# The last FFN pass by tiles, with its residual copied to PSUM, and two sums of the pass in front on GpSimd

## The diff under test

The value product of pass 7 is made tile by tile, with a signal for each. Tiles 0 and 2 land in `ps_c` as before, tiles 1 and 3 in `ps_d`. The tanh of pass 7 is made by halves. ScalarE copies the residual of that sequence into the PSUM tensor that pass 6's values have left (`keep_last`), and DVE's last sums read it from there and write `res` (`add_last`). Both sums of pass 6 go to GpSimd, behind a wait for the low part `act_l` of pass 7; before, DVE made the first. At the start, DVE makes `1 - mu` behind the first normalized tiles and not ahead of them.

```diff
 ACT_LOW_BY = ["dve", "dve", "dve", "dve", "dve", "dve", "dve", "dve"]
-ADD_BY = ["dve", "dve", "pool", "pool", "pool", "dve", "dve", "pool", "dve", "dve", "dve", "dve", "dve", "pool", "dve", "dve", "dve"]
+ADD_BY = ["dve", "dve", "pool", "pool", "pool", "dve", "dve", "pool", "dve", "dve", "dve", "dve", "pool", "pool", "dve", "dve", "dve", "dve"]
 BIAS_BY = ["pool", "pool", "pool", "pool"]
...
-    PARTS = [HALVES] * (2 * B - 1) + [[HALVES[0], slice(T - 2, T - 1), slice(T - 1, T)]]
+    PARTS = [HALVES] * (2 * B - 1) + [[slice(t, t + 1) for t in range(T)]]
...
         act_l_made = {e: signal(f"act_l_made_{e}") for e in ("dve", "pool")}
+        kept_made = signal("kept_made")
         gate_made, gated = signal("gate_made"), signal("gated", 2)
...
+        LAST = 2 * B - 1
...
+        def value(q, tiles):
...
+            alone = q == LAST and tiles.start % 2 == 1
+            return tok(ps_d if alone else PSUM["v", q][0])[:, tiles, :]
...
                 pe.wait_ge(*w_low_made["fv"].at(0))
-                tokens_high(ps, WH["fv"], WL["fv"], act_h[q % 2], TILES[h])
+                if q < LAST:
+                    tokens_high(ps, WH["fv"], WL["fv"], act_h[q % 2], TILES[h])
+                    return
+                tile = act_h[q % 2][:, :, h * P:(h + 1) * P]
+                product(value(q, PARTS[q][h])[:, 0, :], [(tile[:, c, :], w[:, c, :]) for c in range(N) for w in (WH["fv"], WL["fv"])],
+                        stop=False)
...
                 pe.wait_ge(*shared_at(act_l_made, ACT_LOW_BY, q))
-                tokens_low(PSUM["v", q][0], WH["fv"], act_l[q % 2], [HALVES[h]], v_done)
+                if q < LAST:
+                    tokens_low(PSUM["v", q][0], WH["fv"], act_l[q % 2], [HALVES[h]], v_done)
+                    return
+                tile = act_l[q % 2][:, :, h * P:(h + 1) * P]
+                product(value(q, PARTS[q][h])[:, 0, :], [(tile[:, c, :], WH["fv"][:, c, :]) for c in range(N)],
+                        start=False).then_inc(v_done.sem, 1)
...
             v_low(6, 0); v_low(6, 1); r_high(7, 0); r_high(7, 1); r_low(7); v_high(7, 0); v_low(7, 0); v_high(7, 1)
-            v_low(7, 1)
+            v_low(7, 1); v_high(7, 2); v_low(7, 2); v_high(7, 3); v_low(7, 3)
...
-            def make_gate(q):
...
-                act.wait_ge(*r_done.at(q))
+            def make_gate(q, h=None):
...
+                half = slice(0, T) if h is None else HALVES[h]
+                act.wait_ge(*r_done.at(q, None if h is None else h + 1))
                 if q >= 2:
-                    for h in range(2):
-                        act.wait_ge(*shared_at(added, ADD_BY, 2 * (q - 2) + h))
+                    for k in range(2):
+                        act.wait_ge(*shared_at(added, ADD_BY, 2 * (q - 2) + k))
                 ps = PSUM["r", q][0]
-                act.activation(gate[q % 2][:, :, :], tok(ps), ACT.Tanh, scale=0.5).then_inc(gate_made.sem, 1)
+                act.activation(gate[q % 2][:, half, :], tok(ps)[:, half, :], ACT.Tanh, scale=0.5).then_inc(gate_made.sem, 1)
...
+            def keep_last(h):
...
+                act.wait_ge(*gated.at(LAST - 1, h + 1))
+                ps = PSUM["v", LAST - 1][0]
+                act.activation(tok(ps)[:, HALVES[h], :], res[B - 1][:, HALVES[h], :], ACT.Copy).then_inc(kept_made.sem, 1)
...
             relu(6); scale(7, "r", 0); scale(7, "r", 1); square_high(6); relu(7); square(6); mix_high(7, "r", 0)
-            mix_high(7, "r", 1); square_high(7); make_gate(6); square(7); make_gate(7)
+            mix_high(7, "r", 1); square_high(7); make_gate(6); square(7); keep_last(0)
+            make_gate(7, 0); make_gate(7, 1); keep_last(1)
...
                 tiles = PARTS[q][h]
-                dve.wait_ge(*gate_made.at(q))
-                dve.wait_ge(*v_done.at(q, min(h, 1) + 1))
-                ps = PSUM["v", q][0]
+                dve.wait_ge(*gate_made.at(q, h // 2 + 1 if q == LAST else 1))
+                dve.wait_ge(*v_done.at(q, h + 1))
                 part = gate[q % 2][:, tiles, :]
-                dve.scalar_tensor_tensor(out=part, in0=part, scalar=1.0, in1=tok(ps)[:, tiles, :],
+                dve.scalar_tensor_tensor(out=part, in0=part, scalar=1.0, in1=value(q, tiles),
                                          op0=ALU.add, op1=ALU.mult).then_inc(gated.sem, 1)
...
+            def add_last(h):
...
+                tiles = PARTS[LAST][h]
+                dve.wait_ge(*gated.at(LAST, h + 1))
+                dve.wait_ge(*kept_made.at(h // 2))
+                ps = PSUM["v", LAST - 1][0]
+                dve.tensor_tensor(res[B - 1][:, tiles, :], gate[LAST % 2][:, tiles, :], tok(ps)[:, tiles, :],
+                                  ALU.add).then_inc(added["dve"].sem, 1)
...
             dve.memset(minus_half[:, :], -0.5).then_inc(halves_set.sem, 1)
-            stats("1", 0, 0); stats("1", 0, 1); moments("1", 0); one_less_mu(); normalize_first(); stats("1", 1, 0)
+            stats("1", 0, 0); stats("1", 0, 1); moments("1", 0); normalize_first(); one_less_mu(); stats("1", 1, 0)
             stats("1", 1, 1); mix_prev(0, "k", 0); mix_prev(0, "k", 1); moments("1", 1); mix_low(dve, 0, "k")
...
             mix_prev(7, "r", 0); mix_prev(7, "r", 1); act_low(dve, 6); apply_gate(6, 0); mix_low(dve, 7, "r")
-            act_low(dve, 7); apply_gate(6, 1); add_ffn(dve, 6, 0); apply_gate(7, 0); add_ffn(dve, 7, 0)
-            apply_gate(7, 1); apply_gate(7, 2); add_ffn(dve, 7, 1); add_ffn(dve, 7, 2)
+            act_low(dve, 7); apply_gate(6, 1); apply_gate(7, 0); apply_gate(7, 1)
+            add_last(0); apply_gate(7, 2); add_last(1); apply_gate(7, 3); add_last(2); add_last(3)
...
             mix_low(pool, 4, "r"); add_bias(pool, 3); root("2", 1); root("2", 2); mix_low(pool, 5, "k")
-            mix_low(pool, 5, "r"); root("2", 3); mix_low(pool, 6, "r"); add_ffn(pool, 6, 1)
+            mix_low(pool, 5, "r"); root("2", 3); mix_low(pool, 6, "r")
+            pool.wait_ge(*shared_at(act_l_made, ACT_LOW_BY, 7))
+            add_ffn(pool, 6, 0); add_ffn(pool, 6, 1)
```

## The program it belongs to

```python
x = x + 0.5 * ffn(layernorm(x))
x = x + attention(layernorm(x))          # scores over (n, a, b): 16 x 16 heads, summed over tokens
x = x + 0.5 * ffn(layernorm(x))

def ffn(x):
    x_prev = shift_by_one_token(x)       # first token: zeros
    xr = mu_r * x + (1 - mu_r) * x_prev
    xk = mu_k * x + (1 - mu_k) * x_prev
    r = sigmoid(xr @ W_r.T)
    k = square(relu(xk @ W_k.T))
    return r * (k @ W_v.T)
```

## Baseline

| | us |
|---|---|
| time, median of 3 runs (range) | 151.51 (150.88 to 151.98) |
| profiled execution: its own time / span of the slowest core | 151.03 / 149.5 |
| spans of cores 0 to 7 | 149.1, 148.5, 148.5, 148.3, 148.3, 149.5, 149.4, 149.1 |
| TensorE matmuls busy | 142.5 (95%) |
| DVE busy | 120.2 (80%) |
| ScalarE busy | 100.8 (67%) |
| GpSimd busy | 65.7 (44%) |
| DVE idle ahead of `1 - mu`, cores 5 and 6 | 0.84 and 1.50 |

### Profiler output for the unedited kernel

One profiled execution on the slowest core, in us unless ns is written; L12 is line 12 of the kernel. 1 busy time (PEld: TensorE's weight loads), 2 busy tenths in 40 slices (PEclk: granted clock), 3 DMA queues, 4 the chain that ended last, 5 costly groups with the idle time before them and its releaser, 6 DMA issues.

```text
span 149.5 us, 3627 instructions; the slowest of 8 cores (148.3 to 149.5 us)
## 1 busy us (share of the span) xinstructions
PE 142.5 (95%) x1038; PEld 133.4 (89%) x1038; DVE 120.2 (80%) x277; ACT 100.8 (67%) x172; POOL 65.7 (44%) x61
## 2 busy tenths in 40 slices
PE   6998999999999999999999999999999999999990
PEld 6987699899989999979999998999988999889990
DVE  0269999997975969997988989788887799888673
ACT  2127999997986994307993068694597977799520
POOL 1033779556395560973219537800073613700040
PEclk9999999999999999999999999999999999999999
DMA  2999600000000000000000000000000000017015
GB/s 70 199 333 296 208 27 2 0 4 0 0 2 4 0 2 0 2 4 0 0 4 0 0 2 4 0 0 0 4 2 0 0 7 0 0 32 250 3 70 211
DMA packets 5969, 6.52 MB, mean 44 GB/s; under 512 B 576, under 2 KB 5056, under 8 KB 5952
## 3 DMA queue, kind: packets, MB, share of 16 engines
q1 hardware_dynamic: 5392, 5.97, 12.7%
q10 hardware_dynamic: 560, 0.33, 1.2%
HBM read 4.20 MB, written 2.10 MB: 42 GB/s over the span
## 4 chain that ended last, share of the span: by engine, by line
PE 82%; DMA 4%; ACT 4%; issue 3%; DVE 2%; POOL 1%; DVEq 0%; ACTq 0%; POOLq 0%
PE ps_c L333 12%; PE ps_a L333 11%; PE ps_d L347 8%; PE ps_d L408 7%; PE ps_c L341 6%; PE ps_a L341 6%; PE ps_c L318 5%; PE ps_b L310 4%; DMA res<-in_x 4%; PE ps_b L333 4%; PE ps_a L474 3%; PE ps_b L341 3%; PE ps_c L324 2%; PE ps_a L310 2%; PE ps_b L318 2%
## 5 line engine op out<-in xcount | busy, mean ns | idle before, releaser
L276 POOL TENSOR_TENSOR res<-res,gate 128x512 f32<-128x512 f32 x5 | 7.1, 1418 | 21.0 <-DVE gate L751 21.0
L698 DVE BATCH_NORM_STATS2 stats<-res 128x6 f32<-128x256 f32 x32 | 11.6, 412 | 5.7 <-DMA res<-in_x 5.5
L882 POOL TENSOR_SCALAR neg_mean<-mean_var 128x4 f32<-128x4 f32 x8 | 1.8, 228 | 27.6 <-DVE mean_var L704 27.6
L497 PE MATMUL ps_d<-blank 128*128 128x128 f32 x74 | 11.2, 325 | 1.4 <-POOL blank L890 1.4
L497 PEld LDWEIGHTS ps_d<-blank 128*128 128x128 f32 x74 | 11.0, 240 | 1.4 <-issue 1.4
L238 POOL TENSOR_TENSOR mix0r_l<-mix0r,mix0r_h 128x1024 fp32r<-128x1024 f32 x4 | 10.0, 2510 | 3.9 <-ACT mix0r_h L581 3.9
L408 PE MATMUL ps_d<-z_a 128*128 128x256 f32 (+1 forms) x64 | 11.3, 329 | 0.1
L536 ACT ACTIVATE z_f<-res,shift,rstd 128x256 f32<-128x256 f32 x20 | 10.7, 598 | 0.9 <-POOL shift L888 0.9
L408 PEld LDWEIGHTS ps_d<-z_a 128*128 128x128 f32 x64 | 10.0, 191 | 1.4 <-issue 0.5
L268 POOL TENSOR_TENSOR res<-res,bo_all 128x1024 f32<-128x1024 f32 x4 | 9.5, 2384 | 2.9 <-ACT z_a L536 2.9
L245 DVE TENSOR_TENSOR act_l<-act_k,act_h 128x1024 fp32r<-128x1024 f32 x8 | 9.7, 1216 | 1.1 <-ACT act_k L599 1.1
(11 more groups left out here) (221 smaller groups left out, 508.7 us busy)
## 6 DMA issues: line engine op xcount, KB each, us to landing
res<-in_x SPq DMA_DIRECT2D x7, 256.0 KB, 8.7
out<-res SPq DMA_DIRECT2D x7, 256.0 KB, 2.7
res<-in_x ACTq DMA_DIRECT2D x1, 256.0 KB, 6.4
w_fk<-in_f_wk SPq DMA_DIRECT2D x1, 256.0 KB, 6.7
w_fr<-in_f_wr SPq DMA_DIRECT2D x1, 256.0 KB, 8.9
w_fv<-in_f_wv SPq DMA_DIRECT2D x1, 256.0 KB, 8.9
w_k<-in_wk SPq DMA_DIRECT2D x1, 256.0 KB, 9.1
wq_d<-in_wq SPq DMA_DIRECT2D x1, 256.0 KB, 9.8
```

What stands on the lines that cost most here:

```text
L276: eng.tensor_tensor(stream, stream, gate[q % 2][:, part, :], ALU.add).then_inc(added[ADD_BY[2 * q + h]].sem, 1)
L497: pe.matmul(ps_d[:, 0:P], blank[:, :], blank[:, :], start=True, stop=True)
L698: dve.bn_stats(stats_of[n, b][:, t, :], res[b][:, t, :]).then_inc(stat[n].sem, 1)
```

## Measured

The edit hardly moved the run time (-0.46%).

| | before | after |
|---|---|---|
| median | 151.9 us (22 runs) | 151.18 us |
| lowest | 150.88 us | 150.72 us |
| ratio of the times | | 0.9954 (95%: 0.9938 to 0.9970) |
| profiled execution: time / span of the slowest core | 151.03 / 149.5 (core 5) | 151.32 / 149.8 (core 1) |
| from the start of the gate product behind the last matmul (before: of the pair) to the end of the span, mean of 8 cores | 3.68 us | 3.59 us |

The kernel became faster by 0.0046 x 151.9 = 0.7 us (0.5 to 0.9). A few executions in which some cores ran at a clearly lower granted clock (of the kernel after at 165.8 and 166.1 us; later of the kernel before at 154.0, 166.0 and 167.9) count in the medians but in no ratio and no range given here. The median of before over 22 runs is 0.4 us above that of the first three, 151.51.

What follows compares the result with a forecast made beforehand. TensorE was taken to bound the kernel up to its last matmul at 145.68 us, which stays; 151.51 less 0.2 for the tail and 0.1 for the start gave 151.2 us, range 150.3 to 151.9.

Steps and rivals of the forecast that it cites:

- the tail: Sums and stores behind TensorE's last matmul: a gain of 0 to 0.4 us, taken as 0.2.
- the start: First normalized tiles no longer wait for 1 - mu: about half a microsecond on core 6, nothing on core 5; taken as 0.1.
- TensorE's end: Last matmul, over at 145.68 us: the change takes no matmul away, so that point stays.
- SyncE, issuing five stores: End of the kernel: stores queued behind GpSimd's second sum, 0.39 us apart, put the last at 147.45, the time of before.
- the 0.35 us that DVE gains: Behind the last matmul: one gate product and two sums left, so the last sum could be ready near 146.85.
- GpSimd's sums stretch to 2 us each: Pass 6 sums beside DVE's: second ends at 146.6, stores until 148.2, kernel 152.3 us; slower by over 1%: 0.04.

Runs made afterwards that it cites:

- The tail of the change alone: The kernel after, with 1 - mu again made ahead of the first normalized tiles; against before 0.9997 (0.9968 to 1.0025), median 152.18 us.
- the three faster kernels: Last series, against before: whole change 0.9964; before with 1 - mu behind the first normalized tiles 0.9967; before with mu loaded ahead of the identity 0.9966.

## Looking back

### Why the prediction had the right time and missed where it comes from

The prediction was 151.2 us with a range of 150.3 to 151.9, from 151.51 less 0.2 for the tail and 0.1 for the start. Measured were 151.18 us and, against 151.9 for the kernel before, a gain of 0.7 us (0.5 to 0.9). The time was met by luck: the kernel before, with more runs, came out 0.4 us slower than its first three, and that made up for the gain that was forecast too small. The forecast gain of 0.3 us was less than half of the true one.

**The main cause.** At the start DVE made `1 - mu` ahead of the first normalized tiles and so waited for the 2 KB of mu. With that one swap alone the kernel took 0.9967 of before (0.9943 to 0.9990), 0.5 us less, and the whole change on the same chip 0.9964 (0.9941 to 0.9987, so 0.2 to 0.9 us, which holds the 0.7 of the main measurement). With the swap left out and mu merely loaded before the identity it was 0.9966 (0.9943 to 0.9989), where the order of two loads is all that differs. The tail of the change alone took 0.9997 (0.9968 to 1.0025), and the whole change (151.28 us) was no faster than the swap alone (151.27) on the same chip. Some 0.3 of the 0.5 us hold among the executions in which the slowest core kept a granted clock of 0.994 or more (151.57 us before, 151.28 in the three faster kernels). The rest goes with five executions of before at a clock of 0.989, which none of the 36 of the faster kernels showed; that the wait for mu causes them is not shown.

**The step that failed: the swap at the start was taken as worth 0.1 us.** The prediction argued that the slowest core is mostly one with a late x, where mu has landed already; it had read this from one trace. The trace was right for its execution: its slowest core lost nothing to mu, and in a second trace the slowest lost nothing either. But those executions took 151.03 and 151.26 us, and the kernel before ran up to 152.95 in one series. Without the wait, by either of two ways, it ran up to 151.62 and 151.42. The term was mis-sized, 0.1 against 0.5 us (0.3 at full clock), because a median over many executions was forecast from a single one that lay well below it. That mu is what holds the slowest core in the executions of more than 151.65 us remains inferred, as none of them was traced.

**TensorE's end does not move on the change's account: right.** From the first product of the first pass to the last gate product all traced executions need 130.7 to 131.2 us, with and without the change.

**The tail was worth 0 to 0.4 us, taken as 0.2: right in its mechanism, 0.1 us measured.** The prediction said that SyncE, issuing five stores from the end of GpSimd's second sum on, would take back most of the 0.35 us that DVE gains. DVE did gain 0.34 us. The last store went out 1.45 us after the last gate product started, against 1.59 before, and the end of the span came 0.09 us closer (3.59 for 3.68 us). Two sizes were off and cancelled: a sum on GpSimd took 1.27 us, not 1.4 to 1.6, and the stores stood 0.46 to 0.51 us apart, not the 0.39 that one issue lasts. With one of those stores issued by ScalarE the distance fell by another 0.2 us to 3.38, and with it left out, 256 KB less, to 3.33. So the queue took the gain, and leaving out the bytes too brought only 0.05 us more.

The Trainium skill, "DMA: Bandwidth & Descriptors", section "Rules for kernel authors", says that spreading transfers over several issuing engines adds no bandwidth and only saves issue time of the sequencer. The traces agree: with the store on ScalarE the end came 0.2 us sooner, just as the last issue did (1.24 us after the gate product for 1.45), and in their busiest microsecond, 147 to 148, the stores moved 341 GB/s with it and without it.

**Slower because GpSimd's sums stretch to 2 us each (152.3 us): did not happen.** Two sums took 2.54 us together beside a busy DVE.

### What to carry to other kernels

A tiny load that stands behind large ones in a queue can be late (here 2 KB took 6.4 to 7.7 us), and an instruction that waits for it holds all that its engine does next; put that instruction behind the work that does not need it, or load the operand sooner. When the metric is the slowest core of several, look at the spread of the times as well as at the trace: a wait that costs the slowest core nothing in the traced execution can still cost it in the others. Look at the granted clock of the slowest core in each of them too, so that what comes with a lower clock is not put down to the wait. And when the last sums are cut finer, count the stores behind them by the distance of their issues, since one issuing engine can take the gain back.

### What the runs showed of the hardware

- mu, 2 KB, took 6.4 to 7.7 us from issue to landing in the first trace of before, where it stood behind half of x and the identity; loaded ahead of the identity it took 5.0 to 7.2. The Trainium skill, "SBUF — State Buffer", section "The DMA setup-cost knee", puts the fixed part of a transfer at roughly 2 us whatever its size; the 2.1 us from the start of the last issue to the end of the span, a store of 128 KB and its issue included, lie close to it. mu took three times that and more in the trace of before.
- The issue of a store whose data were ready lasted 0.33 to 0.42 us on SyncE, but back to back the issues came 0.46 to 0.51 us apart in the traced core of after.
- Between the executions of one kernel the mean granted clock of the slowest core was mostly 0.994 to 1.000, but 0.989 in five of 28 of before on one chip, the five slowest of them, and 0.983 to 0.989 in 24 of 45 executions of three kernels on another.
- The start of x's statistics varied from 4.4 to 7.5 us between the cores of one execution of after, and that of the first product of the first pass from 12.7 to 15.3. Spans from 146.9 to 149.8 us followed the latter, since the work from there to the last gate product stayed within 0.5 us (130.7 to 131.2) on all of them.
